# Patch embedding with per-image normalisation: chunked statistics loads, 20 instead of 17 tokens ahead of the statistics, and gamma/beta parts stored once

### What is the reference?

```python
lu, ru, ld, rd = _shifts(x)                      # x: 128 x 2 x 104 x 104
concat = jnp.concatenate((x, lu, ru, ld, rd), axis=1)
mean = jnp.mean(concat, axis=(1, 2, 3), keepdims=True)
var = jnp.var(concat, axis=(1, 2, 3), keepdims=True)
normed = (concat - mean) * jax.lax.rsqrt(var + EPS)
normed = normed * gamma[None] + beta[None]
y = jax.lax.conv_general_dilated(normed, W, window_strides=(8, 8), padding='VALID',
                                 dimension_numbers=('NCHW', 'OIHW', 'NCHW'))
y = y + b[None, :, None, None]
...
h = _L0_tok_ref(x, ...)                          # 128 images x 169 tokens x 128
h = h + _L0_attn_ref(_layernorm(h, axis=-1), ...)
h = h + _L0_ffn_ref(_layernorm(h, axis=-1), ...)
```

### What was edited?

- The images are loaded in nine chunks, of 16 images up to image 112 and then two of 8. Row 0 of the tokens is loaded in two pieces (7 and 6 tokens) with two image chunks between them; row 1 in three (4, 3 and 6), the first ahead of the last image chunk.
- 6 groups (20 tokens) instead of 5 (17) are made ahead of the statistics: 5 before the products of the sums, 1 behind them.
- The six distinct parts of gamma and beta are stored once to DRAM by two DMAs that GpSimd issues, and repeated to 12 rows while they are loaded (four DMAs for a row). The first two rows' loads are issued by GpSimd, between tokens 10 and 11 of its scaling. SyncE had issued 12 stores and one load for each row.
- ScalarE evicts group k before it scales the weights of group k + 6; before, it scaled those of group k + 5 and then evicted group k.
- Small ones: two fewer linked steps between the sums and the power, and a constant column for the average.

```diff
-IMAGE_CHUNKS = 8
+CHUNK_AT = [0, 16, 32, 48, 64, 80, 96, 112, 120, IMAGES]
+IMAGE_CHUNKS = len(CHUNK_AT) - 1
...
-        self.gb = dram("gamma_beta_parts", (PARTS, TOKENS * D), BF16)
+        self.gb = dram("gamma_beta_parts", (6, TOKENS * D), BF16)
...
-        T_AT, T_N = [0, 128], [128, TOKENS - 128]
+        PART_ROWS = ((0, 6, slice(0, 6)), (6, 2, slice(0, 6, 3)), (8, 2, slice(1, 6, 3)), (10, 2, slice(0, 6, 3)))
+        T_AT, T_N = [0, 105], [105, TOKENS - 105]
...
-        AHEAD = 5
+        AHEAD = 6
+        ROW_BEGINS = 7
...
                 def load_parts(row):
                     n = GRID * D
-                    sp.dma_start(gbr[0:PARTS, row % 2, :], kept.gb[:, row * n:(row + 1) * n]).then_inc(s_gb[row % 2], 16)
+                    for at, count, of in PART_ROWS:
+                        sp.dma_start(gbr[at:at + count, row % 2, :], kept.gb[of, row * n:(row + 1) * n])\
+                            .then_inc(s_gb[row % 2], 16)
...
-                load_x(0)
-                for c in range(4, IMAGE_CHUNKS):
+                load_x(0, 0, ROW_BEGINS).then_inc(s_xa[0], 16)
+                image_chunk(4)
+                image_chunk(5)
+                load_x(0, ROW_BEGINS).then_inc(s_x[0], 16)
+                for c in range(6, IMAGE_CHUNKS - 1):
                     image_chunk(c)
-                load_x(1)
+                load_x(1, 0, GROUP_N[0]).then_inc(s_xa[1], 16)
+                image_chunk(IMAGE_CHUNKS - 1)
+                load_x(1, GROUP_N[0], ROW_BEGINS).then_inc(s_xb, 16)
+                load_x(1, ROW_BEGINS).then_inc(s_x[1], 16)
...
-                gb = kept.gb.rearrange("(q r) (t e) -> t q r e", q=2, e=D)
-                for j in range(2):
-                    sp.wait_ge(s_ch, 6 * (j + 1))
-                    for q in range(2):
-                        for at, n in ((0, 3), (3, 2), (5, 1)):
-                            sp.dma_start(gb[T_AT[j]:T_AT[j] + T_N[j], q, at:at + n, :],
-                                         part[0:T_N[j], j, q, 0:n, :]).then_inc(s_gbw, 16)
-                sp.wait_ge(s_gbw, 16 * 12)
-                sp.wait_ge(s_set, SET)
-                load_parts(0)
-                load_parts(1)
...
                 for k in range(ALL_GROUPS + 4):
+                    if k < ALL_GROUPS:
+                        evacuate(k)
                     if AHEAD + k < ALL_GROUPS:
                         for t in tokens_of(AHEAD + k):
                             scale_weights(t)
-                    if k < ALL_GROUPS:
-                        evacuate(k)
...
-                for t in range(EARLY):
+                def store_parts(j):
+                    gb = kept.gb.rearrange("r (t e) -> t r e", e=D)
+                    nc.gpsimd.dma_start(gb[T_AT[j]:T_AT[j] + T_N[j], :, :],
+                                        part[0:T_N[j], j, :, :, :].rearrange("t q r e -> t (q r) e")).then_inc(s_gbw, 16)
+                def load_first_parts():
+                    n = GRID * D
+                    pool.wait_ge(s_gbw, 16 * 2)
+                    pool.wait_ge(s_set, SET)
+                    for row in range(2):
+                        for at, count, of in PART_ROWS:
+                            nc.gpsimd.dma_start(gbr[at:at + count, row, :], kept.gb[of, row * n:(row + 1) * n])\
+                                .then_inc(s_gb0[row], 16)
+                for t in range(4):
                     scale_weights(t)
-                pool.wait_ge(s_set, SET)
+                store_parts(0)
+                store_parts(1)
+                for t in range(4, 11):
+                    scale_weights(t)
+                load_first_parts()
+                for t in range(11, EARLY):
+                    scale_weights(t)
...
-                for q in range(GROUPS):
+                for q in range(AHEAD - 1):
                     early_products(q)
                 pe.wait_ge(s_sums, 4)
...
-                for q in range(GROUPS, AHEAD):
-                    early_products(q)
+                early_products(AHEAD - 1)
```

More of the change, by code:

```diff
@@ L169, in tokens @@
         EDGE = TOKENS - INNER
-        PER_CHUNK = IMAGES // IMAGE_CHUNKS
+        FIRST_CHUNKS = 5
         x_img = hnT[:, 0:ALL].rearrange("p (b t) -> p b t", t=TOKENS)
@@ L191, in tokens @@
         sp3 = sb("image_parts", [128, 2, 3], BF16)
-        stp = sb("image_part_columns", [128, 2, 6])
+        stp = sb("image_part_columns", [128, PARTS])
         stT = sb("image_parts_T", [128, IMAGES], BF16)
@@ L206, in tokens @@
         mhalf = sb("minus_half", [128, 4])
+        share5 = sb("five_of_all_pixels", [128, 1])
         eps = sb("eps", [128, 4])
@@ L217, in tokens @@
         s_x, s_gb = ([sem(f"{n}{i}") for i in range(2)] for n in ("x_row_loaded", "parts_row_loaded"))
+        s_xa = [sem(f"x_row{i}_begun") for i in range(2)]
+        s_xb = sem("x_row1_second_group")
+        s_gb0 = [sem(f"parts_row{i}_loaded_first") for i in range(2)]
         s_set, s_idb = sem("constants_set"), sem("ident_cast")
@@ L227, in tokens, with images @@
         s_hn, s_tp, s_hnT = sem("hn_ready"), sem("hn_transposed"), sem("hnT_written")
-        SET = 4
-        T_AT, T_N = [0, 128], [128, TOKENS - 128]
+        SET = 5
+        PART_ROWS = ((0, 6, slice(0, 6)), (6, 2, slice(0, 6, 3)), (8, 2, slice(1, 6, 3)), (10, 2, slice(0, 6, 3)))
+        def images(c):
+            return slice(CHUNK_AT[c], CHUNK_AT[c + 1])
+        T_AT, T_N = [0, 105], [105, TOKENS - 105]
         ALL_GROUPS = GROUPS * GRID
-        AHEAD = 5
+        AHEAD = 6
+        ROW_BEGINS = 7
         def group(q):
@@ L263, in image_chunk, with load_x @@
                 def image_chunk(c):
[L264 to L269, removed]
+                    at = slice(CHUNK_AT[c] * TOKENS, CHUNK_AT[c + 1] * TOKENS)
+                    sp.dma_start(hnT[:, at], x_img_dram[:, at]).then_inc(s_img[c], 16)
+                def load_x(row, first=0, last=GRID):
+                    n, of_row = TILES_IN * IMAGES, row * GRID
+                    return sp.dma_start(x[:, row % 2, first * n:last * n],
+                                        x_dram[:, (of_row + first) * n:(of_row + last) * n])
                 def load_parts(row):
                     n = GRID * D
-                    sp.dma_start(gbr[0:PARTS, row % 2, :], kept.gb[:, row * n:(row + 1) * n]).then_inc(s_gb[row % 2], 16)
+                    for at, count, of in PART_ROWS:
+                        sp.dma_start(gbr[at:at + count, row % 2, :], kept.gb[of, row * n:(row + 1) * n])\
+                            .then_inc(s_gb[row % 2], 16)
                 def store_h(row):
@@ L314, in _ @@
                     if row + 1 < GRID:
-                        load_x(row + 1)
+                        load_x(row + 1).then_inc(s_x[(row + 1) % 2], 16)
                         if row == 1:
@@ L329, in square_edges @@
                 def square_edges(c):
-                    b = slice(c * PER_CHUNK, (c + 1) * PER_CHUNK)
+                    b = images(c)
                     act.wait_ge(s_img[c], 16)
@@ L401, in _ @@
                     scale_weights(t)
-                for c in range(4, IMAGE_CHUNKS):
+                upto = 4
+                for c, tokens_then in ((4, 8), (5, 13), (6, 14), (7, 15), (8, EARLY)):
                     square_edges(c)
-                    for t in range(2 * c - 4, 2 * c - 2):
+                    for t in range(upto, tokens_then):
                         scale_weights(t)
-                for t in range(2 * IMAGE_CHUNKS - 4, EARLY):
-                    scale_weights(t)
+                    upto = tokens_then
                 for k in range(ALL_GROUPS + 4):
+                    if k < ALL_GROUPS:
+                        evacuate(k)
                     if AHEAD + k < ALL_GROUPS:
@@ L421, in _ @@
                 nc.gpsimd.memset(eps[:, :], LN_EPS).then_inc(s_set, 1)
+                nc.gpsimd.memset(share5[:, :], 3.0 / PIXELS).then_inc(s_set, 1)
                 nc.gpsimd.memset(gbr[:, :, :], 0.0).then_inc(s_set, 1)
@@ L474, in image_moments @@
                     dve.wait_ge(s_img[c], 16)
-                    for b in range(c * PER_CHUNK, (c + 1) * PER_CHUNK):
+                    for b in range(CHUNK_AT[c], CHUNK_AT[c + 1]):
                         nc.vector.bn_stats(bn[:, b, :], x_img[:, b, 0:INNER])
-                    b = slice(c * PER_CHUNK, (c + 1) * PER_CHUNK)
+                    b = images(c)
                     nc.vector.tensor_reduce(edge[:, 0, b], x_img[:, b, INNER:], AX.X, ALU.add).then_inc(s_bn16, 1)
                 def edge_squares(c):
-                    b = slice(c * PER_CHUNK, (c + 1) * PER_CHUNK)
+                    b = images(c)
                     dve.wait_ge(s_sq, c + 1)
@@ L485, in totals @@
                 def totals(half):
-                    b = slice(half * IMAGES // 2, (half + 1) * IMAGES // 2)
+                    chunks = [FIRST_CHUNKS, IMAGE_CHUNKS][half]
+                    b = slice(half * CHUNK_AT[FIRST_CHUNKS], CHUNK_AT[chunks])
```

(42 more changed lines are left out.)

### What does the profiler show before the change?

The page is one execution under the profiler, slowest core; times in us unless marked ns, Lnnn a source line. Parts: engine busy times, 40 slices in busy tenths (PEclk is TensorE's granted clock), DMA queues, the critical chain, the costliest instruction groups (busy, mean ns, idle before and its releaser), DMA issues. The chain is left out here.

```text
span 901.4 us, 26579 instructions
## 1 busy us (share of the span) xinstructions
PE 793.8 (88%) x7924; PEld 723.0 (80%) x7925; DVE 680.9 (76%) x2571; ACT 632.7 (70%) x1375; POOL 558.4 (62%) x649
## 2 busy tenths in 40 slices
PE   3569999999599999999999998069999999999994
PEld 2569999999387888888888897058999999999973
DVE  5779999999758565766765677447888888888872
ACT  1658999999665555666555554058989899899882
POOL 3429999999403315475473676706666666687864
PEclk9789999999799999999999999569999999999997
DMA  8957888885313223233332231322332323333320
GB/s 355 427 197 289 324 304 310 308 287 214 123 31 96 93 71 103 72 112 92 87 88 61 78 90 53 104 57 74 89 86 83 86 78 83 82 86 88 86 72 4
DMA packets 72877, 122.24 MB, mean 136 GB/s; under 512 B 13714, under 2 KB 61291, under 8 KB 70107
## 3 DMA queue, kind: packets, MB, share of 16 engines
q1 hardware_dynamic: 60170, 98.15, 33.0%
q0 software_dynamic: 12048, 22.53, 7.6%
q10 hardware_dynamic: 576, 0.54, 0.2%
HBM read 85.86 MB, written 36.38 MB: 136 GB/s over the span
## 5 line engine op out<-in xcount | busy, mean ns | idle before, releaser
L875 POOL DMA_INDIRECT rows_by_expert<-attn_payload,attn_row_index x171 | 170.4, 996 | 176.3 <-DVE attn_row_index L1150 126.9
L1513 POOL DMA_INDIRECT out<-ffn_out_rows,ffn_rows x184 | 202.0, 1098 | 105.9 <-DVE ffn_x_n L1574 62.8
L649 PE MATMUL bank<-tok_scaled_weights,tok_x_row 128*128 128x128 f32 x1216 | 144.8, 276 | 2.0 <-DVE tok_scaled_weights L570 2.0
L649 PEld LDWEIGHTS bank<-tok_scaled_weights,tok_x_row 128*128 128x128 f32 x1216 | 140.4, 192 | 7.5 <-DVE tok_scaled_weights L570 6.0
L1542 ACT ACTIVATE ffn_gelu<-bank,b_sb 128x256 f32<-128x256 f32 x368 | 144.1, 481 | 2.6 <-PE bank L1643 2.6
L437 POOL TENSOR_SCALAR tok_scaled_weights<-tok_w,tok_gamma 128x128 f32<-128x128 f32 x169 | 117.9, 708 | 22.1 <-PE bank L634 18.5
L1659 PE MATMUL bank<-w_hi,ffn_gelu_hi 128*128 x736 | 131.1, 219 | 0.0
L1591 DVE TENSOR_TENSOR ffn_gelu_lo<-ffn_gelu,ffn_gelu_hi 128x1024 f16<-128x1024 f32 x92 | 112.7, 1225 | 23.9 <-ACT ffn_gelu_hi L1553 21.8
L1661 PE MATMUL bank<-w_hi,ffn_gelu_lo 128*128 x736 | 130.3, 219 | 0.0
L1660 PE MATMUL bank<-w_lo,ffn_gelu_hi 128*128 x736 | 130.1, 218 | 0.1
L350 ACT ACTIVATE tok_scaled_weights<-tok_w,tok_gamma 128x128 f32<-128x128 f32 x355 | 115.8, 390 | 18.7 <-PE bank L634 8.7
(11 more groups left out here) (211 smaller groups left out, 2029.7 us busy)
## 6 DMA issues: line engine op xcount, KB each, us to landing
tok_x_row<-x_tiles SPq DMA_DIRECT2D x13, 3328.0 KB, 12.6
ffn_rows<-rows_by_expert SPq DMA_DIRECT2D x92, 132.0 KB, 2.2
hnT<-x_img SPq DMA_DIRECT2D x8, 1352.0 KB, 22.4
h_rows<-tok_h_row SPq DMA_DIRECT2D x13, 832.0 KB, 13.1
attn_h_in<-h_rows SPq DMA_DIRECT2D x42, 192.0 KB
attn_w_ffn_f<-w SPq DMA_DIRECT2D x8, 512.0 KB, 4.2
out<-ffn_out_rows,ffn_rows POOLq DMA_INDIRECT x184
rows_by_expert<-attn_payload,attn_row_index POOLq DMA_INDIRECT x171
```

The costliest lines, as they stand in the source:

```text
L649: last = nc.tensor.matmul(o, tile(t, k), wg[:, t % 4, k, :], start=False, stop=k == TILES_IN - 1 and i == n - 1)
L875: nc.gpsimd.indirect_dma_start(out=kept.by_expert[:, :], out_offset=bass.IndirectOffsetOnAxis(ap=idx[0:rows, b % 4, TILES * j + k:TILES * ...
L1513: nc.gpsimd.indirect_dma_start(out=out[:, :], out_offset=bass.IndirectOffsetOnAxis(ap=pay[:, j % SLOT_UNROLL, k, D + 3:D + 4].bitcast(I32) ...
```

### How fast was the old version?

| | |
|---|---|
| median of 3 runs | 902.29 us (899.18 to 903.63) |
| profiled execution | 903.21 us |
| its span in the profile | 901.4 us |
| TensorE busy | 793.8 us (88%) |
| VectorE busy | 680.9 us (76%) |
| ScalarE busy | 632.7 us (70%) |
| GpSimd busy | 558.4 us (62%) |
| DMA, GB/s in the first 10 us slices of the span | 322, 356, 430, 425, 422, 69, 301 |
| granted TensorE clock, same slices | 1.00, 1.00, 0.51, 0.81, 1.00, 0.72, 0.94 |

### What was predicted before the run?

Statistics bound the kernel until about 65 us, then a loop with TensorE busy without a gap. Earlier start and three fewer loop tokens gain about 8 us, GpSimd's DMAs take back 1 to 2, leaving 6.8: 895.5 us (890 to 901.5).

### Faster or slower?

Change in run time: -1.2%.

| | before | after |
|---|---|---|
| median of 4 runs | 902.91 us (899.18 to 903.63) | 891.29 us (888.94 to 893.04) |
| ratio | | 0.9877, 95% interval 0.9855 to 0.9899 |
| profiled execution, its span | 903.21 us, 901.4 us | 891.76 us, 889.9 us |
| row loads of the steady loop, mean distance over eight rows | 14.14 us | 13.74 us |

The kernel became 1.2% faster, 11.6 us between the medians; 895.5 us was forecast. All these runs are fast ones, yet the sixteen single runs of the kernel before on record lie either at 899.2 to 899.7 us or at 902.2 to 903.9 us (the profiled one at 903.21), so a difference of 4 us between two single runs says little, and the events inside a trace say more. The mean distance is taken from the first and the last of nine loads of `x_row`: (201.16 - 88.01) / 8 before, (188.96 - 79.08) / 8 after.

A forecast was written before the change was run, and what follows sets the result against it.

The forecast's parts named there:

- 5.6 for the start: Ahead of the steady loop: the loop starts near 59.5 us instead of 65.09, before 0.8 us for the first eviction.
- VectorE stood idle for 5.92 us ahead of the fifth chunk, and some 3.6 us of it go: Image statistics: moving 6 of 13 row-0 tokens behind two chunks lands the fifth chunk some 3.6 us earlier.
- The sums' products move to about 52 us: End of the statistics: the products of the sums start at about 52 us instead of 55.72.
- Three tokens between the sums and the transpose take about 6 us: Between the sums' products and the transpose: three early tokens take about 6 us, where four took 7.6.
- Less 0.8 us for the first eviction, which now stands ahead of the scaling: At the steady loop's start: the first eviction, now ahead of the scaling, takes 0.8 us off the gain.
- Ten DMAs by GpSimd cost 1.0 us each and take back 1 to 2 us: Early tokens: GpSimd's ten DMA issues, eight between tokens 10 and 11, cost about 1.0 us each, taking back 1 to 2.
- Three tokens fewer in the loop are worth 3.2 us: Steady loop: three fewer tokens, at 1.07 us each, save 3.2 us.
- The loop itself keeps its load on every engine, so I carry 6.8 us to the end: Steady loop: load on every engine stays the same, so about 6.8 us of gain reaches the kernel's end.
- The way to the other side: GpSimd's issues over 1 us, TensorE starved, its clock lower, evictions slowing the loop 0.2 us a group: about 908 us; slower: 0.07.

### Why was the prediction right, and which step of it was wrong?

The main cause of the measured gain lies ahead of attention, in three parts. In the profiled executions attention's first matmul moved from 245.12 to 233.80 us, 11.3 us of the 11.6 us between the medians. The earlier start of the loop gives 4.9 us, its better pace 4.7 us, the three tokens fewer in it 3.2 us, and 1.45 us is given back at its end. The prediction had 6.8 us: 5.6 for the start, 3.2 for the tokens, less 0.8 for the first eviction and less 1.2 for GpSimd's DMAs, and nothing for the pace. So the direction was right and the start and the tokens were right in kind, but the largest single thing it missed, 4.7 us of pace, was no part of its mechanism. Of the 4.5 us by which it fell short, 4.7 are the pace and 1.3 the start (3.6 us net of the two costs, 4.9 measured), less the 1.45 at the end. That the time still fell inside 890 to 901.5 us, 1.3 us from its edge, is in part luck: without the 1.45 us given back at the stage's end, which it did not have either, the time would have been below 890.

- **"VectorE stood idle for 5.92 us ahead of the fifth chunk, and some 3.6 us of it go": right.** The chunk's statistics started at 29.86 us instead of 33.36. With the old order of the loads put back alone, that start was 34.36 us, the loop began 4.6 us later, and the kernel took 895.57 us instead of 891.29. This is one of the two things that move the loop's start. The other is the sixth group: with 17 tokens ahead in the new kernel the loop began 2.3 us later. Together these are more than the 4.9 us gained, so the two overlap: late sums leave TensorE idle ahead of them again. The new loads put alone into the kernel before were not run.
- **"The sums' products move to about 52 us": they started at 53.12.** From the fifth chunk to the sums VectorE took 23.26 us instead of 22.36; of these 0.9 us, 0.63 are a wait for the seventh chunk.
- **"Three tokens between the sums and the transpose take about 6 us": mis-sized, 4.61 us.** I scaled the 7.6 us of four tokens, but those had run at a low clock. Before, TensorE had stood idle for 6.67 us ahead of the sums and the granted clock was 0.50 from 56 to 60 us, the lower of its two levels (1.2 GHz of 2.4); after, a fifth group fills that gap, the idle time is 1.21 us, and the clock stays at 1.00. With 17 tokens ahead in the new kernel, the idle time was 7.46 us, the clock 0.50, and the stretch took 7.7 us. The Trainium skill's page "TensorE: Matmul & The Clock Gate", section "What's actually happening", says that the array's default state is throttled to 1.2 GHz and that activity releases it to 2.4 GHz; the trace agrees, with 0.50 after long idle time and 1.00 once TensorE is busy. By the pace of the tokens at the full clock, four of them would have taken 5.0 us, so of the 3.0 us gained here some 2.6 are the clock and 0.4 the token (an estimate). With the clock at 1.00 VectorE's chain behind the sums ends last: the transpose waits 0.55 us for it.
- **"Less 0.8 us for the first eviction, which now stands ahead of the scaling": right.** From the transpose to the loop's first product 2.50 us pass instead of 1.79. With this order alone put into the kernel before they were 2.49.
- **"Ten DMAs by GpSimd cost 1.0 us each and take back 1 to 2 us": wrong.** The eight in one block took 4.09 us, 0.51 each; the row I took the price from is an indirect DMA. TensorE never waited for the weights that GpSimd made behind that block. It had just waited 1.75 us, until 38.42, for the second piece of row 0, which gave the block (37.32 to 41.41 us) more slack. With the parts issued by SyncE instead, the bias products started at 58.61 us, no earlier than with GpSimd's (58.66), and TensorE waited 1.64 us for row 2, which SyncE had asked for 10.7 us later.
- **"Three tokens fewer in the loop are worth 3.2 us": right, but only half of it stays.** They are worth 3.17 us; the stage's end is 1.45 us longer, because one more group is still to be evicted and normalised after the last product. With 17 tokens ahead the stretch from the last product to attention was 15.9 us in each of three kernels, with 20 it was 17.33.
- **"The loop itself keeps its load on every engine, so I carry 6.8 us to the end": this is the step that failed.** The load is the same and the pace is not: a row took 14.14 us before and takes 13.74 now, which is worth 4.7 us. The diff lets ScalarE evict a group ahead of scaling the next weights, and I had counted that only as 0.8 us at the loop's first group and as a danger to its pace. Put alone into the kernel before, this order gave rows 13.73 us apart and 898.06 us, ratio 0.9955 (0.9931 to 0.998). I had read that TensorE was busy without a gap, and had taken the pace from one short row (13.96 us). The waits from 80 to 200 us said otherwise: VectorE waited 2.4 us for evictions, and TensorE's weight loads waited 4.1 us for VectorE's weights, once a row, at its first group. With the new order alone both waits were gone.
- **The way to the other side** needed evictions that hold up the banks. It exists: with six groups ahead and the old order, a row took 15.47 us and the kernel 910.93 us (one run). The change comes with the order that avoids it.

The change was also said to have two fewer linked steps between the sums and the power. The code has four in both kernels, and the chain was no shorter: from the sums' products to the end of VectorE's part columns 4.62 us passed before (55.72 to 60.34) and 4.55 after (53.12 to 57.67). What remains open is why the seventh chunk came late, by which VectorE waited 0.63 us for it; with the parts issued by SyncE it did not wait, nor did it with 17 tokens ahead.

### What carries over to other kernels?

In an in-order engine, put the instruction that others wait for (an eviction) ahead of work that itself waits for a third engine (scaling into a ring); here this moved no load at all and was worth as much as the rearranged loads (4.5 us for the order alone in the kernel before, 4.3 us lost with the old loads in the kernel after). A loop can still lose 3% to a small wait that comes once a row: from 80 to 200 us VectorE was busy for 116.36 of 120 us, and 118.75 without that wait. Look at the waits of every engine in such a loop, TensorE's weight loads included, and at the distances between several rows, before calling it bound. And work taken ahead of a serial chain pays twice if it also fills idle time in which TensorE's clock fell, as it did here.

### What did the runs show of the hardware that I had not expected?

- Issuing a direct DMA took GpSimd 0.51 us each for eight loads of 6.5 to 19.5 KB (4.09 us together) and 0.92 us each for two stores of 157.5 and 96 KB (1.84 us together), against 997 ns for an indirect one.
- GpSimd's DMAs did not queue behind SyncE's here. Issues with their size and median time to landing, kernel after:

```profile
gamma_beta_parts<-tok_parts POOLq DMA_DIRECT2D x1, 157.5 KB, 6.9
...
tok_parts_row<-gamma_beta_parts POOLq DMA_DIRECT2D x6, 6.5 KB, 5.3
...
w_qkv<-w_q SPq DMA_DIRECT2D x1, 64.0 KB, 26.4
```

  In the same stretch, 64 KB on SyncE's queue took 26.4 us to land and 157.5 KB on GpSimd's 6.9 us, with some 400 GB/s moving all the time. The Trainium skill's page "DMA: Bandwidth & Descriptors", section "Queues, rings and completion order", says that each DMA engine goes round the queue rows that have work for it, a packet from each. The landing times fit that; the order of the packets is not shown.
- Sums that come earlier do not always help. With the parts issued by SyncE, their products started at 52.15 us, 1.0 us earlier than in the kernel after, and the transpose at 57.68 (57.73 there). The windows of TensorE in that run:

```profile
50.00:52.00 2.00, 0.53 (x5) 1.00 0.95 233
52.00:54.00 2.00, 1.85 (x16) 1.00 0.14 32
54.00:56.00 2.00, 2.00 (x12) 0.52 0.11 30
56.00:58.00 2.00, 1.95 (x11) 0.63 0.85 223
```

  TensorE had been idle for 1.63 us ahead of the sums; the clock was still 1.00 when it went on and fell to 0.52 two microseconds later, while it was busy. In the kernel after, idle for 1.21 us there, it did not fall. With the old loads the same was seen twice: after 2.82 us of idle time up to 36.17 us the clock was 0.88 from 36 to 38 and 0.50 from 38 to 40, and after the 2.91 us ahead of the sums it was 1.00 from 56 to 58 and 0.50 from 58 to 60, TensorE being busy. So a low clock can show up behind idle time, in work that follows it; which idle time brought it on is not shown.
